# Start of a four-layer conditioned block on 8 cores: SyncE's later loads behind the landing of the first block, and another order of the first up products

## The edit

SyncE issues the first block and x of tile 1, then waits until the first block has landed; behind that wait it issues up quarter 1, then X, then up quarters 2 and 3 and all the rest as before. The two loads on ScalarE's queue are as they were. In `first_ups`, TensorE runs high by high and high activations by low weights for both tiles before the first product of low activations; before, all three passes of tile 0 came ahead of those of tile 1.

```diff
@@ -343,8 +343,10 @@
 
                 sp.dma_start(first[:, :], first_in).then_inc(first_ld, 16)
                 sp.dma_start(x_t1[:, :, :], x_turned_1).then_inc(xt1_ld, 16)
+                sp.wait_ge(first_ld, 16)
+                load_up(1)
                 load_x(0)
-                for q in range(1, QUARTERS):
+                for q in range(2, QUARTERS):
                     load_up(q)
                 sp.dma_start(small[:, :], consts).then_inc(small_ld, 16)
                 sp.dma_start(hb[1][:, :, :], x_turned).then_inc(xt_ld, 16)
@@ -1144,6 +1146,7 @@
                         pe.matmul(a_u[t][:, :], a_hi[:, t, 0], hi[0], start=True, stop=False)
                         pe.wait_ge(up_lo_first, 1)
                         pe.matmul(a_u[t][:, :], a_hi[:, t, 0], lo[0], start=False, stop=False)
+                    for t in range(2):
                         pe.wait_ge((a_lo_dve, a_lo_pool)[t], 1)
                         pe.matmul(a_u[t][:, :], a_lo[:, t, 0], hi[0], start=False, stop=False)
                     pe.wait_ge(up_hi_made, 2)
```

## The computation

```python
scale = cond @ norm_w.T + 1.0
ms = jnp.mean(x * x, axis=-1, keepdims=True)
h = x * (scale[:, None, :] * jax.lax.rsqrt(ms + EPS))
u = h @ up_w.T                       # up_w is 2048 x 256
val, gate = jnp.split(u, 2, axis=-1)
h = val * jax.nn.gelu(gate, approximate=False)
hq = act_quant(h)                    # rows to 8 bit, by their largest value
y = hq @ weight_quant(down_w).T + x  # layer 0
# layer 1: adaptive RMS norm, attention with 16 heads, adaptive norm, SwiGLU
# layer 2: layer norm with a conditioned bias
# layer 3: adapter whose weights are made per sequence from h_lang @ Wdd.T, h_lang @ Wdu.T
```

## Baseline

| | |
|---|---|
| time of three runs | 141.74 us median (140.44 to 154.82) |
| profiled execution | 140.41 us, span of the slowest core 138.6 us (cores: 136.2 to 138.6) |
| granted TensorE clock | 0.998 to 1.000 on all cores |
| busy share: PE, PEld, DVE, ACT, POOL | 93%, 69%, 61%, 58%, 38% |
| DMA | 32.23 MB, mean 232 GB/s |
| store of the output, 128 KB, from issue to landing | 1.7 us, median of 4 |
| chain that ended last | PE 64%, ACT 11%, DVE 7%, DMA 7%, POOL 5%, issue 4% |

### Its profile

The page is one execution under the profiler, slowest core; times in us unless marked ns, Lnnn a source line. Parts: engine busy times, 40 slices in busy tenths (PEclk is TensorE's granted clock), DMA queues, the critical chain, the costliest instruction groups (busy, mean ns, idle before and its releaser), DMA issues.

```text
span 138.6 us, 3015 instructions; the slowest of 8 cores (136.2 to 138.6 us)
## 1 busy us (share of the span) xinstructions
PE 129.6 (93%) x1146; PEld 95.0 (69%) x1146; DVE 85.0 (61%) x182; ACT 80.9 (58%) x169; POOL 53.2 (38%) x76
## 2 busy tenths in 40 slices
PE   6969999999999999999998988999999999999892
PEld 2337786857545785677466646488979899999670
DVE  0077877599698148655385777361635539997730
ACT  4078673994559879885995367452334343334551
POOL 4054987000110005697298010232255458750500
PEclk9999999999999999999999999999999999999999
DMA  3699999994999999999999979999943692000012
GB/s 65 122 385 270 257 296 400 312 336 165 293 239 303 296 371 331 300 369 329 380 322 298 326 177 371 246 261 316 204 130 57 178 341 93 2 0 0 17 66 76
DMA packets 9263, 32.23 MB, mean 232 GB/s; under 512 B 1360, under 2 KB 4192, under 8 KB 6432
## 3 DMA queue, kind: packets, MB, share of 16 engines
q1 hardware_dynamic: 8928, 31.49, 73.7%
q10 hardware_dynamic: 320, 0.54, 1.8%
HBM read 29.39 MB, written 2.64 MB: 231 GB/s over the span
## 4 chain that ended last, share of the span: by engine, by line
PE 64%; ACT 11%; DVE 7%; DMA 7%; POOL 5%; issue 4%; SPq 1%; ACTq 0%; DVEq 0%
PE bank_h L1181 8%; DMA ring<-w_up 7%; PE bank_pair L76 4%; PE bank_pair L78 3%; PE bank_pair L77 3%; PE bank_g L1296 3%; PE bank_g L1201 3%; PE bank_u L1201 3%; PE bank_p L1258 2%; PE bank_pair L1248 2%; PE bank_p L76 2%; PE bank_o L76 2%; PE bank_p L78 2%; PE bank_p L77 2%; PE bank_o L78 2%
## 5 line engine op out<-in xcount | busy, mean ns | idle before, releaser
L499 POOL TENSOR_TENSOR act_lo<-act_f,act_hi 128x256 fp32r<-128x256 f32 x15 | 12.0, 802 | 25.5 <-ACT act_hi L726 25.5
L1181 PE MATMUL bank_h<-ring,small 128*32 128x512 f32 x128 | 16.9, 601 | 0.5 <-ACT hy_out L570 0.5
L491 POOL TENSOR_TENSOR wc_lo<-wc_raw,wc_hi 128x1024 fp32r<-128x1024 f32 x6 | 14.1, 2364 | 4.9 <-ACT wc_hi L577 3.8
L411 POOL TENSOR_SCALAR mean_sq<-sumsq 128x2 f32<-128x2 f32 x6 | 1.5, 246 | 33.0 <-ACT xn L527 32.5
L726 ACT ACTIVATE act_hi<-act_f 128x256 fp32r<-128x256 f32 x16 | 6.7, 418 | 11.5 <-DVE act_f L1000 11.5
L938 DVE TENSOR_REDUCE s_max<-bank_pair 128x8 f32<-128x512 f32 x8 | 5.5, 690 | 8.1 <-PE bank_pair L1248 8.0
L76 PE MATMUL bank_pair<-h_hi,wc_hi 128*128 128x256 f32 x32 | 9.4, 292 | 0.8 <-issue 0.8
L76 PE MATMUL bank_p<-h_hi,wc_hi 128*128 128x256 f32 x32 | 9.2, 288 | 0.1
L78 PE MATMUL bank_p<-h_hi,wc_lo 128*128 128x256 f32 x32 | 8.9, 279 | 0.0
L77 PE MATMUL bank_p<-h_lo,wc_hi 128*128 128x256 f32 x32 | 8.9, 279 | 0.0
L77 PE MATMUL bank_pair<-h_lo,wc_hi 128*128 128x256 f32 x32 | 8.9, 278 | 0.0
(11 more groups left out here) (245 smaller groups left out, 389.8 us busy)
## 6 DMA issues: line engine op xcount, KB each, us to landing
ring<-w_hyper SPq DMA_DIRECT2D x16, 1024.0 KB, 12.1
wc_raw<-w_ffn SPq DMA_DIRECT2D x3, 1024.0 KB, 12.9
ring<-w_up SPq DMA_DIRECT2D x3, 512.0 KB, 10.1
ring<-w_down SPq DMA_DIRECT2D x1, 1024.0 KB, 15.2
wb<-w_attn SPq DMA_DIRECT2D x1, 1024.0 KB, 17.8
adapter_weights<-hy_out SPq DMA_DIRECT2D x16, 64.0 KB, 9.8
adapter_weights<-hy_more SPq DMA_DIRECT2D x16, 64.0 KB, 9.6
nat<-natural_rows SPq DMA_DIRECT2D x2, 512.0 KB, 12.9
```

The source lines that it names most:

```text
L491: pool.tensor_tensor(wc_lo[:, i, cols], wc_raw[:, i, cols], wc_hi[:, i, cols].bitcast(F32), ALU.subtract).then_inc(ffn_lo_made, 1)
L499: pool.tensor_tensor(act_lo[:, m], act_f[:, m % 2], act_hi[:, m].bitcast(F32), ALU.subtract).then_inc(act_lo_made, 1)
L1181: ins = pe.matmul(bank_h[32 * j:32 * (j + 1), :], cond2[:, :], slot_of(HYPER_PIECE[k])[:, j * 512:(j + 1) * 512], start=True, stop=True)
```

## On the chip

New time over old: 1.0175, so slower.

| | before | after |
|---|---|---|
| time, median | 141.09 us (4 runs; 140.44 of the three other than the one of 154.82) | 142.75 us (142.27 to 143.99, 4 runs) |
| ratio of undisturbed runs | 1 | 1.0175, 95% interval 1.0123 to 1.0227 |
| profiled execution | 140.41 us, span 138.6 us | 142.43 us, span 140.6 us |
| spans of the cores | 136.2 to 138.6 us | 136.8 to 140.6 us |
| DMA in the chain that ended last | 7% | 8% (X 5%, the first block 3%) |

The account below looks back on a forecast made before the run. The first ten microseconds were taken as bound by load waits, chiefly 9.05 us for the first up weights. From 141.7 us, plus 0.5 of a 0.6 us later cast, with nothing for product order: 142.2 us, range 140.2 to 143.8.

Parts of the forecast that it names:

- its own step: Whole kernel: 0.5 of the 0.6 us later cast start reaches the end, as the wait ahead of TensorE gives a little back.
- The loads behind the first block take little from it, so holding them back hastens it by little: Start of the kernel: only 0.6 MB moved by 6.8 us, about the first block and first up quarter; later loads take little.
- the other way that the forecast named: First block and quarter land 1 us sooner, second quarter and X near 9.5, cast before 10.7: kernel about 141.0 us.
- Quarter 1 at 10.1 us: Behind the gate: the 512 KB second up quarter takes about 3.2 us and lands at 10.1, against use at 11.17 before.
- X behind it at 10.6, the cast at 11.8, so 0.6 us: ScalarE: X lands at 10.6, its squares take 1.2 us ahead of the quarter's cast, which starts near 11.8, 0.6 us later.
- its own rate of 364 GB/s: DMA rate in the stretch after 6.8 us in the kernel before; the landing estimates rest on the profile's rates.
- The new order of the first products gives nothing: TensorE's first up products: saves about 0.2 us up to 11.1, but TensorE waits until 12.58 for the second quarter: nothing.
- Deferred loads absorbed later: Loads after the gate: some 0.6 MB is deferred, which later loads can mostly absorb, their users coming late too.

## Review

### Why the prediction was right in its direction and too small in size

The main cause (quarter 1 is the second of the four up quarters): X, now issued behind a wait for the first block and behind 512 KB of up weights, lands last. On the later core of each pair the last of the two loads landed at 11.1 to 11.9 us where it had been at 10.6 to 11.3, and the 0.8 us of squares of X, which had run while the weights were on their way, now stand between X and the casts. The casts start 1.45 us later there (mean of four cores, 12.5 against 11.06 us), and the rest of the kernel follows at a fixed distance. On top, TensorE idles up to 3.4 us, and the cores with the longest gaps, 2.9 and 3.4 us, had their clock halved for a while, 1.1 us more. Each half of the change gives a part of it, and the parts don't add up: quarter 1 ahead of X without a wait took 1.0042 of the time before, the wait with X ahead of quarter 1 took 1.0147 (two runs, 1.0044 to 1.025), both together 1.0175; the later cores at full clock took 1.05, 1.28 and 1.52 us more. With both loads ahead of the wait they landed as before, and those cores took only 0.18 us more, though the time was 1.0087. That the forecast of 142.2 us came near the 142.75 measured is in part luck: it started from 141.7 us, the median of three runs of which one took 154.82, where the kernel before takes 140.4; its own step was 0.5 us and the measured one is 2.4.

- *The loads behind the first block take little from it, so holding them back hastens it by little*: nearer right than core 3 makes it look. Core 3 moved 355 GB/s between 3.5 and 5.0 us where it had 72, and its first block landed at 4.9 us where it had landed at 6.8. But in three profiled kernels with the wait straight behind the first loads it landed at 4.1 to 7.0 us (mean of 24 cores 5.3), and in three with all loads queued at 4.2 to 7.2 (mean 5.8): 0.5 us. The faster block did not help either way: the first products started 1.3 us sooner on core 3, and TensorE then waited that much longer for quarter 1. So the other way that the forecast named, a first block 1 us sooner and with it quarter 1 and X near 9.5 us, failed at its second half: the block came 1.9 us sooner on core 3, the loads did not.
- *Quarter 1 at 10.1 us*: on core 3 it landed at 10.1, by two errors that cancel. It was issued at 4.92 us, not at 6.9 as the forecast had it, and took 5.2 us to land, not 3.2. Where the first block did land near 7 us, on core 0 with X first behind the wait and on core 0 with products of zeros in the gap, quarter 1 landed at 13.5 and 12.4 us.
- *X behind it at 10.6, the cast at 11.8, so 0.6 us*: the term that was mis-sized. X landed at 11.7 and the cast started at 12.52, 1.35 us later than before. The squares took 0.8 us, not the 1.2 that the forecast gave them, so its miss on X, 1.1 us, shows only in part; by its own rate of 364 GB/s it should also have put X at 10.8. The estimate let the queue fill again within one round trip and then run at its full rate. Core 3 moved 29 GB/s for 1.8 us behind the wait and only 108 between 8.3 and 9.7 us. Across a pair the wait passes a late first block on: core 5, which passed its wait 1.6 us after core 4, had 111 GB/s between 6.0 and 8.5 us beside core 4's 338. The forecast was read off one core, and the time is that of the later core of a pair.
- *The clock*: it was in no term of the sum. All four executions of the changed kernel had cores with a reduced clock, 9 cores of 32; with ten products of zeros in the gap, none had, and the kernel took 142.18 us instead of 142.75. That difference alone is within the spread, the rows of the clock are not: 1.00 instead of 0.57 in the stretch from 14 to 18 us. The kernel before is not free of it: 10 of 29 executions had a core at 0.988 or less.
- *The new order of the first products gives nothing*: right. Alone it took 0.9974 of the time before, interval 0.9932 to 1.0016.
- *Deferred loads absorbed later*: consistent. On cores at full clock what follows the start of quarter 1 takes 125.3 to 125.6 us in the changed kernel, and 125.0 to 126.5 before, where the core with 126.5 waited 1.10 us for the next up quarter. The two cores that lost their clock cannot show it; one of them, core 3, waited 0.60 and 1.20 us for the next two quarters.

By the spans of the slowest core, averaged over the executions, the loss is 2.5 us (138.67 to 141.15). Where every core kept its clock the kernel before has 138.37 us (20 executions), the one with quarter 1 ahead of X and no wait 139.23 (7), and the one with products of zeros in the gap 140.40 (4). So the late loads cost about 2.0 us, 0.9 of them from the order alone; the products of zeros give back 0.75 us, and 0.3 us of lost clock is in the kernel before as well. With four executions for each of the two changed forms that split is rough. What stays open: how much of the late landing is the empty queue and how much the partner core that takes the rate. That the queue runs empty behind the wait shows on every core of the changed kernel, early or late: 20 to 184 GB/s between 1 and 2 us behind its wait, least on the four later ones (20 to 49). From 6.0 to 8.5 us the pair 4 and 5 fell from 607 to 449 GB/s together and the split went from even to three to one; no run separated the two.

### What to carry to other kernels

A wait that holds back later loads speeds up the load ahead of it by little, here 0.5 us on average, and pays with an empty queue behind it; with the wait placed behind the loads of the path, here X and quarter 1, the loss fell by half, and it never became a gain. Such a wait also turns a late first load into a late start of all that follows. Before loads are reordered, look at what the consumer does with each: a load whose data needs work of its own ahead of the next step (here 0.8 us of squares in program order) belongs ahead of the larger one. And read the start on every core: when the spans less one early instruction are a constant, the slowest core's value of that instruction is the forecast. And compare more than one execution of a core before calling a single landing faster: which core of a pair is the late one changes from one execution to the next.

### What the hardware showed that was not expected

- A small first load is slow on some cores, whatever is queued behind it. Where the first block landed at 6.0 us or later, the core moved 72 to 215 GB/s between 3.5 and 5.0 us with all loads queued behind it (ten cores in three profiled kernels, nine of them at 140 or less) and 153 to 219 with them held back (six cores in three); where it landed sooner, 100 to 358 with them and 193 to 361 without. So the queued loads slow it somewhat, but less than the 72 against 355 GB/s of core 3 suggests.
- Two cores of a pair part early and stay apart: in the profiled executions of both kernels one core of each pair (0 and 1, 2 and 3, 4 and 5, 6 and 7) started quarter 1's products at 11.1 to 12.4 us, the other at 12.0 to 12.7 us before and 13.4 to 14.2 us after.
- In the profiled execution of the changed kernel the clock fell only on the cores with the longest gap (2.9 and 3.4 us of idle TensorE, granted clock 0.57 in the stretch behind), not on two with gaps of 2.3 and 2.4 us. With X first behind the wait it fell on a core with a gap of 3.64 us, not on two with 2.68 and 2.76. The Trainium skill, page TensorE: Matmul & The Clock Gate, section HAM oscillation — how this bites in real kernels, describes just this: matmuls that wait for a DMA find the array at the lower clock when they go on. These traces agree. But with X and quarter 1 ahead of the wait one core ran at half its clock from 12 to 14 us and had no such gap, only three of 1.11, 1.17 and 0.49 us from 6 to 10.5 us, so the length of one gap doesn't settle it.
